# Moving weight conversions between engines and splitting a value fold in a two-layer transformer kernel

## The edit

- Layer 0 up chunk 3 is converted on ScalarE behind the fifth silu instead of the second.
- Layer 0 gate: the low part of chunk 2 goes from VectorE (between the f0 statistics and rows) to GpSimd, behind the f0 power. The scaling of chunk 0 goes from GpSimd to ScalarE, behind the first exponentials; the subtraction of chunk 1 goes ahead of the power.
- Layer 1 up: the low part of chunk 0 goes from VectorE (behind the probabilities) to GpSimd (behind the l1 power).
- The value fold of layer 1 is done in three pieces, before the transposes of the l1 rows, behind them, and behind the scores, in another bank; two `warm` groups there (three products) fall away. `rows_before(1)` and `values1(0)` move ahead.
- One `warm` product of 256 columns ahead of the query products, and five instead of three products of 512 columns ahead of the values of layer 0.

```diff
-        LO_ENGINE = [["PPDP", "PPPP", ""], ["DDDPP", "DDDPP", "PPDDD"]]
+        LO_ENGINE = [["PPPP", "PPPP", ""], ["DDDPP", "PDDPP", "PPDDD"]]
 # TensorE
             spread_keys(1)
+            warm(1, acc_ps[:, 0:TOK])
             for t in range(TILES):
                 pe.wait_ge(xnt_done["q0"], t + 1)
                 pe.matmul(q_bank[t], wq_t, xn_t[:, t, :], start=False, stop=True).then_inc(query_mm, 1)
...
-            warm(3)
+            warm(5)
...
             mm.then_inc(fold_k_mm, 1)
-            warm(2)
+            def values_fold(pairs):
+                for k in pairs:
+                    rows, c = slice(64 * (k % 2), 64 * (k % 2) + 64), k // 2
+                    mm = pe.matmul(acc_ps[rows, c * P:(c + 1) * P], v1_pair[:, k, :, :].rearrange("p h j -> p (h j)"), wo1[:, k, :],
+                                   start=True, stop=(k > 0))
+                return mm
+            pe.wait_ge(y_done, TILES)
+            pe.wait_ge(kv_done, 4)
+            pe.wait_ge(ld_wo1, 16)
+            values_fold((0, 1))
             turn_rows("l1", lat_bank)
-            warm(1)
+            pe.matmul(acc_ps[0:2 * KEYS, 0:P], ones_row[:, P - KEYS:P + KEYS], rows_sb[:, P:2 * P], start=False, stop=True)
+            values_fold((2, 3))
             pe.wait_ge(fold_k_done, 1)
             for u in range(UNITS):
                 pe.wait_ge(xnt_done["l1"], u // 2 + 1)
                 pe.matmul(score1_bank[u], ...).then_inc(score1_mm, 1)
-            pe.wait_ge(kv_done, 4)
-            pe.wait_ge(ld_wo1, 16)
-            for k in range(8):
-                rows, c = slice(64 * (k % 2), 64 * (k % 2) + 64), k // 2
-                mm = pe.matmul(up_ps[rows, 0, c * P:(c + 1) * P], ...)
-                if k == 0:
-                    pe.matmul(up_ps[0:2 * KEYS, 0, 0:P], ones_row[:, P - KEYS:P + KEYS], rows_sb[:, P:2 * P], start=False, stop=True)
-            mm.then_inc(fold_v_mm, 1)
+            values_fold(range(4, 8)).then_inc(fold_v_mm, 1)
...
             rows_before(0)
+            rows_before(1)
             turn1(0)
             turn1(1)
-            rows_before(1)
+            values1(0)
             turn1(2)
-            values1(0)
             turn1(3)
             values1(1)
 # ScalarE
             exponentials(0)
+            first_cols = chunk_cols(0, 0, 0)
+            act.wait_ge(whi_done[0][0], 1)
+            act.activation(w0_raw[0][:, first_cols], w0_raw[0][:, first_cols], ACT.Copy, scale=SW).then_inc(scaled_act, 1)
             exponentials(1)
...
-            after_silu = {0: [(0, 1, 2)], 1: [(0, 1, 3)]}
+            after_silu = {0: [(0, 1, 2)], 4: [(0, 1, 3)]}
...
-                if u == UNITS - 1:
-                    act.wait_ge(fold_v_mm, 1)
-                    act.activation(fold_v[:, :, :], up_ps[:, 0, :].rearrange("p (c d) -> p c d", c=4), ACT.Copy).then_inc(fold_v_done, 1)
+            act.wait_ge(fold_v_mm, 1)
+            act.activation(fold_v[:, :, :], acc_ps[:, :].rearrange("p (c d) -> p c d", c=4), ACT.Copy).then_inc(fold_v_done, 1)
 # VectorE
-            rows_and_norm("f0", out_mm, xa_bank, lambda: split_low(dve, 0, 0, 2, wlo_dve))
+            rows_and_norm("f0", out_mm, xa_bank, lambda: None)
...
-            split_low(dve, 1, 1, 0, wlo_dve)
             split_low(dve, 1, 1, 1, wlo_dve)
 # GpSimd
-            split_low(pool, 0, 0, 0, wlo_pool)
-            scale_weights(pool, 0, 0, 1)
+            pool.wait_ge(scaled_act, 1)
+            less_high(pool, 0, 0, 0, wlo_pool)
+            split_low(pool, 0, 0, 1, wlo_pool)
             inverse_sigma("f0")
-            less_high(pool, 0, 0, 1, wlo_pool)
+            split_low(pool, 0, 0, 2, wlo_pool)
...
             inverse_sigma("l1")
+            split_low(pool, 1, 1, 0, wlo_pool)
```

More of the change, by code:

```diff
@@ L249, in build_program @@
         whi_done = [[sem(f"whi{y}_{k}") for k in range(3)] for y in (0, 1)]
-        LO_ENGINE = [["PPDP", "PPPP", ""], ["DDDPP", "DDDPP", "PPDDD"]]
+        LO_ENGINE = [["PPPP", "PPPP", ""], ["DDDPP", "PDDPP", "PPDDD"]]
         wlo_dve, wlo_pool = ([[sem(f"wlo_{e}{y}_{k}") if e in LO_ENGINE[y][k] else None for k in range(3)] for y in (0, 1)] for e in "DP")
-        scaled = sem("scaled")
+        scaled, scaled_act = sem("scaled"), sem("scaled_act")
         ghi_done, glo_done = sem("ghi_done"), sem("glo_done")
@@ L335, in less_high @@
             cols = chunk_cols(layer, which, c)
-            engine.wait_ge(scaled, scaled_count[0])
+            if scaled_count[0]:
+                engine.wait_ge(scaled, scaled_count[0])
             engine.tensor_tensor(lo[:, which, cols], raw[which][:, cols], hi[:, which, cols], ALU.subtract).then_inc(done[layer][which], 1)
@@ L670, in _ @@
                           start=True, stop=True).then_inc(score1_mm, 1)
-            pe.wait_ge(kv_done, 4)
-            pe.wait_ge(ld_wo1, 16)
-            for k in range(8):
-                rows, c = slice(64 * (k % 2), 64 * (k % 2) + 64), k // 2
-                mm = pe.matmul(up_ps[rows, 0, c * P:(c + 1) * P], v1_pair[:, k, :, :].rearrange("p h j -> p (h j)"), wo1[:, k, :],
-                               start=True, stop=(k > 0))
-                if k == 0:
-                    pe.matmul(up_ps[0:2 * KEYS, 0, 0:P], ones_row[:, P - KEYS:P + KEYS], rows_sb[:, P:2 * P], start=False, stop=True)
-            mm.then_inc(fold_v_mm, 1)
+            values_fold(range(4, 8)).then_inc(fold_v_mm, 1)
             def values1(u):
@@ L701, in rows_before @@
                     pe.wait_ge(exp1_done, 3)
-                else:
-                    pe.wait_ge(fold_v_done, 1)
                 pe.matmul(x2_bank[t], ident, x1[:, t, :], start=True, stop=False)
             rows_before(0)
+            rows_before(1)
             turn1(0)
             turn1(1)
-            rows_before(1)
+            values1(0)
             turn1(2)
-            values1(0)
             turn1(3)
```

## The program it belongs to

```python
x = x + L0_xattn(layernorm(x), ctx, ctx, mask, ...)   # 16 heads of 8, keys and values projected by wq
x = x + L0_ffn(layernorm(x), ...)                     # 32 experts of 64 plus 128 shared; top 4 of 8 groups, top 6 experts
x = x + L1_xattn(layernorm(x), ctx, ...)              # own layer norms, 16 heads of 64, scores clipped to +-11
x = x + L1_ffn(layernorm(x), ...)                     # 4 usable experts of 704, top 2

def ffn(xf):                       # both feed-forward parts, per expert, weighted by the routing
    return (silu(xf @ gate.T) * (xf @ up.T)) @ down.T
def attention(lat, ctx):           # layer 1
    q, k, v = lat @ Wq, *split(ctx @ Wkv)
    p = softmax(clip(q @ k.T * 64 ** -0.5, -11, 11))
    return (p @ v) @ Wo + bo
```

## The kernel as it stood

| | |
|---|---|
| median of 3 runs | 89.52 us (89.5 to 90.1) |
| profiled execution: time, span of its slowest core | 89.96 us, 88.4 us |
| TensorE busy (products) | 79.7 us, 90% |
| VectorE, ScalarE, GpSimd busy | 59.0, 50.6, 54.9 us |
| chain that ended last, by engine | TensorE 69%, VectorE 9%, issue 9%, DMA 4%, GpSimd 3%, ScalarE 2% |

### Its profile

The page is one execution under the profiler, slowest core; times in us unless marked ns, Lnnn a source line. Parts: engine busy times, 40 slices in busy tenths (PEclk is TensorE's granted clock), DMA queues, the critical chain, the costliest instruction groups (busy, mean ns, idle before and its releaser), DMA issues.

```text
span 88.4 us, 2395 instructions; the slowest of 8 cores (86.6 to 88.4 us)
## 1 busy us (share of the span) xinstructions
PE 79.7 (90%) x652; PEld 59.6 (67%) x652; DVE 59.0 (67%) x178; ACT 50.6 (57%) x108; POOL 54.9 (62%) x64
## 2 busy tenths in 40 slices
PE   2989996789697999999999799997999999999980
PEld 1268883641485888788789367933868877778950
DVE  2077759985766579989916568855658869975510
ACT  0614934585479899600038465797778595855400
POOL 6031555995999999599003017049999686799910
PEclk9999999999999999999999999999999999999999
DMA  0799999999997100099089100000000000000001
GB/s 0 198 265 212 333 315 250 345 337 336 339 347 293 67 0 0 0 301 359 4 250 357 46 0 0 7 0 0 0 0 4 7 4 0 0 0 7 0 0 59
DMA packets 3102, 11.14 MB, mean 126 GB/s; under 512 B 489, under 2 KB 1042, under 8 KB 2578
## 3 DMA queue, kind: packets, MB, share of 16 engines
q1 hardware_dynamic: 2944, 10.84, 37.6%
q10 hardware_dynamic: 146, 0.16, 1.0%
HBM read 10.86 MB, written 0.13 MB: 124 GB/s over the span
## 4 chain that ended last, share of the span: by engine, by line
PE 69%; DVE 9%; issue 9%; DMA 4%; POOL 3%; ACT 2%; DVEq 0%; ACTq 0%; POOLq 0%
PE acc_ps L587 10%; PE up_ps L560 6%; PE up_ps L562 5%; PE up_ps L561 5%; DMA keys_sb<-keys 4%; PE gate_ps L532 3%; PE acc_ps L595 3%; PE acc_ps L597 2%; PE acc_ps L596 2%; PE gate_ps L533 2%; PE gate_ps L536 2%; PE acc_ps L399 2%; POOL rstd_f L1271 2%; PE m_ps L574 2%; PE m_ps L428 2%
## 5 line engine op out<-in xcount | busy, mean ns | idle before, releaser
L330 POOL TENSOR_TENSOR w_raw<-w_raw,weight_scale 128x512 f32<-128x512 f32 (+1 forms) x13 | 15.0, 1156 | 0.9 <-ACT w1hi L757 0.9
L1319 POOL TENSOR_TENSOR hid_lo<-wkv_sb,hid_hi 128x512 f16<-128x512 f32 x10 | 12.0, 1226 | 2.3 <-ACT hid_hi L819 2.3
L1150 DVE SCALAR_TENSOR_TENSOR wkv_sb<-up_ps,silu 128x512 f32<-128x512 f32 (+1 forms) x12 | 7.9, 664 | 3.4 <-PE up_ps L562 3.1
L587 PE MATMUL acc_ps<-wkv_sb,w_raw 128*128 128x256 f32 x38 | 9.4, 384 | 0.0
L399 PE MATMUL acc_ps<-zeros 128*128 128x512 f16 (+1 forms) x29 | 9.3, 446 | 0.0
L819 ACT ACTIVATE hid_hi<-wkv_sb 128x512 f16<-128x512 f32 x10 | 6.3, 627 | 5.0 <-DVE wkv_sb L1150 5.0
L337 POOL TENSOR_TENSOR w0lo<-w_raw,w0hi 128x512 f16<-128x512 f32 (+1 forms) x7 | 8.6, 1225 | 0.9
L337 POOL TENSOR_TENSOR w1lo<-w_raw,w1hi 128x640 f16<-128x640 f32 (+1 forms) x6 | 8.2, 1361 | 0.9
L757 ACT ACTIVATE w1hi<-w_raw 128x512 f16<-128x512 f32 (+1 forms) x15 | 8.7, 646 | 0.0
L587 PEld LDWEIGHTS acc_ps<-wkv_sb,w_raw 128*128 128x128 f32 x38 | 6.7, 190 | 1.1 <-issue 0.3
L318 DVE SCALAR_TENSOR_TENSOR w1lo<-w_raw,w1hi 128x512 f16<-128x512 f32 x9 | 7.1, 802 | 0.2 <-issue 0.2
(11 more groups left out here) (288 smaller groups left out, 222.1 us busy)
## 6 DMA issues: line engine op xcount, KB each, us to landing
w_raw<-w_gate SPq DMA_DIRECT2D x1, 1408.0 KB, 18.7
w_raw<-w_up SPq DMA_DIRECT2D x1, 1408.0 KB, 8.4
w_raw<-w_down SPq DMA_DIRECT2D x1, 1408.0 KB, 7.0
wkv_sb<-wkv SPq DMA_DIRECT2D x1, 1024.0 KB, 10.0
w_raw<-w_gate SPq DMA_DIRECT2D x3, 256.0 KB, 5.8
w_raw<-w_up SPq DMA_DIRECT2D x1, 576.0 KB, 11.7
w_raw<-w_down SPq DMA_DIRECT2D x1, 576.0 KB, 14.4
w_raw<-w_up SPq DMA_DIRECT2D x2, 256.0 KB, 11.3
```

Of the source, the lines that this page charges most:

```text
L330: engine.tensor_tensor(raw[:, cols], raw[:, cols], weight_scale[:, :].broadcast_to((P, cols.stop - cols.start)), ALU.mult).then_inc(scaled, 1)
L587: mm = pe.matmul(acc_ps[:, 0:TOK], WEIGHTS[layer][0][2][:, s * P:(s + 1) * P], hid[:, n % RING, i * TOK:(i + 1) * TOK], start=(s == 0), st ...
L1150: done = dve.scalar_tensor_tensor(hid[:, r, 0:w], factor, COMB * (SW if n in FLOAT_STEPS else 1.0), silu[:, step_of(n)[1], 0:w], op0=ALU.m ...
L1319: pool.tensor_tensor(hid_lo[:, n % RING, :], hid[:, n % RING, :], hid_hi[:, n % RING, :], ALU.subtract).then_inc(lo_done, 1)
```

## Timing with the edit

The kernel now needs 2.5% more time.

The changed kernel took 91.89 us (91.77 to 92.31, four runs) against 89.63 us (89.5 to 90.1): 1.0251 times the kernel before, 95% interval 1.0200 to 1.0302. Its profiled execution took 91.90 us with a slowest core of 90.3 us; that core is core 4.

A forecast was written before the change was run, and what follows sets the result against it. The prediction took a serial chain with TensorE at 69% of the span as the bound; 89.52 + 0.4 + 0.2 - 0.45 gave about 89.6 us, range 88.8 to 90.3.

The forecast's parts named there:

- a loss of 0.4 us in layer 0: Layer 0 feed-forward: first up products wait until about 29.04 us for GpSimd's late low half, having started at 28.66: +0.4 us.
- a loss of 0.2 us in early attention: Early attention: the added 256-column product stands on the chain at its neighbours' slow pace, 0.85 us for four: +0.2 us.
- a gain of 0.45 us in layer 1 attention: Layer 1 attention: first value products (0.51 us) run before the last two turns; ScalarE's conversions keep part: -0.45 us.
- both earlier gains: Layer 0: gate products start 0.37 us earlier; the later up conversion removes most of a 0.50 us silu wait.
- GpSimd's chain: Layer 0, behind the f0 power: a whole chunk, 2.30 us with its gaps, where one subtraction of 1.14 us stood.
- The prediction's own way to a lost gain: Part of the slower case, 90.45 us: GpSimd's extra chunk beside VectorE's l1 norm eats the layer 1 gain.

## Review

### Why the prediction was wrong

The prediction was 89.6 us, no change, from a loss of 0.4 us in layer 0, a loss of 0.2 us in early attention and a gain of 0.45 us in layer 1 attention (the terms add up to 89.67 us). The kernel took 91.89 us, 2.5% more. In the slowest cores of the two profiles the way from the f0 variance (the statistics of the layer norm ahead of the layer 0 feed-forward part) to the result grew by 2.94 us (65.31 to 68.25): 1.4 us by TensorE's clock, 0.75 us in layer 0, 0.43 us in the layer 1 feed-forward part and 0.3 us in layer 1 attention. The variance itself came 0.98 us earlier, of which 0.43 us is that the slowest core of the profile before began its first product later; the rest lies within the spread of the cores.

**The main cause: TensorE's clock.** The change took away three products of zeros, 512 columns each, around the transposes of the layer 1 rows, and put narrow fold products there. The prediction counted the removed products as nothing; this is the step that failed. On four of eight cores the granted clock fell from 1.00 to 0.50 as the scores began, from 2.4 to 1.2 GHz, and the stretch from the first score to the next layer norm took 7.59 to 7.73 us instead of 6.50 us on the cores that kept it. The whole way to the result was 1.1 to 1.4 us longer on these cores than on their neighbours (67.92 to 68.25 against 66.84 us), and the slowest core sets the time. What the engine did before it fell: in the 2.3 us ahead of the scores it ran eight fold passes, two transposes and a bias product, where the kernel before ran the three wide products and the two transposes. These lines show the wide products before (core 6), and the fold and bias products that stand there now (core 4):

```profile
48.38 0.59 PE L399 MATMUL acc_ps<-zeros 128*128 128x512 f16 x2
...
49.73 0.38 PE L399 MATMUL acc_ps<-zeros 128*128 128x512 f16 x1
```

```profile
48.26 0.44 PE L670 MATMUL acc_ps<-wo_sb,v_pair 128*64 128x128 f32 x4
...
49.60 0.43 PE L679 MATMUL acc_ps<-rows_sb,ones_row 1*64 1x128 f32 x2
...
49.96 0.63 PE L670 MATMUL acc_ps<-wo_sb,v_pair 128*64 128x128 f32 x4
```

With the three products put back into the changed kernel no core of the profile fell. With only these three taken out of the kernel before, where nothing takes their place, 19 of 54 core records (one core in one execution, a fall told by its mean clock) show a fall against none of 166 with them, and the time rose by a factor of 1.0117 (1.0060 to 1.0175). With GpSimd's added split of layer 1 weights taken away and the products still missing, five of eight cores fell, so it is not that split. Which cores fall in an execution, and what in the wide products holds the clock, stays open: in the last two microseconds ahead of the scores TensorE was busy for 0.64 and 0.98 of the time on a core that fell and on one that did not, and for 0.71 and 0.82 in the kernel before. The Trainium skill ("TensorE: Matmul & The Clock Gate", Part 1) says that the array's clock has a half and a full state and that recent activity decides between them; the trace agrees with the two levels, 0.50 and 1.00.

**Layer 0: the mechanism was right, the size was off.** The prediction said that GpSimd, with a whole chunk more behind the f0 power, would deliver the first up chunk late and that both earlier gains would end in that wait, for a net loss of 0.4 us. The wait was there, 1.60 us of TensorE on the low half of the first up chunk, and the power did fall from 1.06 to 0.71 us; the net loss was 0.75 us (25.14 to 25.89 us from the variance to the end of layer 0). The mis-sized term is GpSimd's chain: it was summed without the 0.47 us pause between the scaling and the subtraction of the first up chunk, 0.33 us more than the usual 0.14 us. The pause stands at the same instruction on all eight cores and is gone when the old order is put back; what makes it stays open. With the gate conversion alone put back as before, layer 0 took 24.78 us: GpSimd's longer chain cost 1.11 us, and the up conversion moved behind the fifth silu is worth 0.36 us by itself.

**Early attention: the loss of 0.2 us did not come.** The added product of 256 columns was put at 0.2 us on the chain. It took 0.21 us, but in place of a wait: it and the query products together took 0.67 us, as the query products alone had before. From the first keys product to the f0 variance the median core took 15.04 us instead of 15.45 us; as the cores of the kernel before range from 14.25 to 15.60 us, a gain by the change is not shown.

**Layer 1 attention: the gain of 0.45 us did not come either.** It was to come from running the first value products ahead of the last two turns. On the cores that kept their clock the stretch from the scores to the f1 statistics (of the next layer norm) shrank by 0.09 us only, because the last probabilities, ready on VectorE at 55.50 us on core 5, still had one turn, one copy and three of four value products behind them. And the scores began 0.27 us later than before (4.84 against 4.57 us behind the end of layer 0): the bias product and the second piece of the fold, meant to fill a wait, sit in front of them in TensorE's order and end after the first rows are ready. From the end of layer 0 to the first layer 1 gate product these cores took 15.93 us against 15.65 us, a loss of 0.28 us. With the clock held by the idle products and both weight splits put back, a core at full clock took 65.30 us from variance to result against 65.32 us before; as layer 0 gained 0.36 us in it by the moved up conversion, the layer 1 pieces and products together still lose about as much. The prediction's own way to a lost gain, GpSimd's extra chunk beside VectorE's layer norm, is not it: the two instructions that write the rows took 0.41 and 0.40 us before and after.

**Layer 1 feed-forward: 0.43 us that the prediction did not have.** The first up products start 7.50 us behind the first gate product instead of 7.07 us. They wait 0.32 us for the first of VectorE's two low rows, which take 2.27 us beside GpSimd's weight conversion instead of 1.60 us. Before (core 6) VectorE starts 0.03 us ahead of GpSimd, in the changed kernel (core 4) GpSimd 0.36 us ahead of VectorE:

```profile
67.44 1.60 DVE L1245 SCALAR_TENSOR_TENSOR xclo<-weighted,xchi 128x256 f16<-128x256 f32 x2 [0.28 <-ACT xchi L893]
67.47 1.29 POOL L330 TENSOR_TENSOR w_raw<-w_raw,weight_scale 128x512 f32<-128x512 f32 x1
```

```profile
68.85 1.04 POOL L330 TENSOR_TENSOR w_raw<-w_raw,weight_scale 128x512 f32<-128x512 f32 x1
...
69.21 2.27 DVE L1253 SCALAR_TENSOR_TENSOR xclo<-weighted,xchi 128x256 f16<-128x256 f32 x2 [0.28 <-ACT xchi L902]
...
70.32 0.27 PE L562 MATMUL up_ps<-xchi,w1hi 128*128 128x256 f16 x1 [0.32 <-DVE xclo L1253]
```

With the idle products and the old gate conversion put back, one core at full clock differed from the other three: GpSimd had started 0.01 us ahead of VectorE on the slow cores, and VectorE 0.01 us ahead on the fast one. The Trainium skill ("SBUF — State Buffer", Who interferes with whom) says that a VectorE instruction with two inputs in SBUF and a GpSimd instruction that reads SBUF share a port, and that the one that issues first holds it while the other blocks; the trace agrees: 2.61 and 1.04 us in one order, 1.60 and 1.32 us in the other. With the layer 1 chunk given back to VectorE as well, both cores at full clock took 7.02 us.

### What to carry to other kernels

An idle product ahead of a stretch bound by TensorE is not free to remove: price its removal as that stretch at the half clock, on the slowest of eight cores (here 1.1 to 1.4 us), and fill a wait with real products only beside it, not instead of it. When work moves to an engine that feeds the chain, add up that engine's whole queue to the next thing that TensorE waits for; where that queue is what binds, an earlier start of the chain only lengthens the wait. Where VectorE and GpSimd read SBUF in the same stretch, a shift of 0.01 us decided here which of them was slow.

### What the runs showed of the hardware

- In the scores the granted clock falls on some cores only, with the same program on all: four of eight in the profile of the changed kernel, five of eight with the layer 1 chunk back on VectorE, one of eight in the kernel before without its idle products, none with the old gate conversion put back. The last still shows it in three of eleven executions.
- On the chips of the experiments the clock went to 0.81 from 26 to 28 us on, for pairs of cores: 2, 3, 6 and 7 in one profile, all but 2 and 3 in another, all but 6 and 7 in a third.
- GpSimd paused for 0.47 us (0.14 us elsewhere) at one fixed instruction of its program, waiting for nothing that the profile shows: on every core of the three profiled kernels with the new order of the gate conversion, and on none of the others.
- The f0 power on two elements per partition took 1.06 us beside a VectorE split and 0.71 us without it.
